# A graph layer on one core: x loaded into the accumulator, bias written into a table, index bounds spread by TensorE, scatters without a bounds check

### What is the reference?

```python
h = jnp.maximum(_layernorm(x, axis=-1), 0.0)          # x: 6250 x 128
msg_x = norm[:, None] * h[col]                        # 206,250 edges; col = dst, sorted
agg   = segment_sum(msg_x, row, num_segments=6250)    # row = src, not sorted
agg_e = segment_sum(norm[:, None] * edge_attr, row)   # edge_attr: 206,250 x 32
out   = x + concatenate([agg, agg_e], axis=1) @ W + b # W: 160 x 128
```

### What does the change do?

- x is loaded straight into the accumulator `xb_sb`, and GpSimd's addition of x and bias goes. The bias is repeated into `b_rows`, and the first of the three tables is initialized with it instead of with zeros.
- The bounds of dst are no longer written to DRAM and read back to all partitions. VectorE puts them on diagonals, and TensorE multiplies these by ones into PSUM; the reductions come after the statistics of part 1 instead of part 0.
- The tables get 128 more rows. A repeated source gets the index `NP + partition` (one of those rows) instead of one past the bound, and the scatters of the main pass carry no bounds check and set no bound register.
- Negation of the mean and the root go to ScalarE (the 1e-5 as its bias), the root ahead of h. Some loads and the writes of the tables are issued in another order.

```diff
-    tables = [nc.dram_tensor(f"table{r}", (NP, F), F32).ap() for r in range(TABLES)]
+    tables = [nc.dram_tensor(f"table{r}", (NP + P, F), F32).ap() for r in range(TABLES)]
...
-        x_sb = area_x[:].rearrange("p (t f) -> p t f", f=F)
...
+        x_sb = xb_sb
...
+        ends_ps = [TC_ps[:, 0:3 * P], R_ps[:, 2 * 512:2 * 512 + 3 * P]]
+        diag = area_x[:, 0:6 * P].rearrange("p (a c) -> p a c", c=P)
+        ones_f = area_x[:, 6 * P:7 * P]
...
-            sp.wait_ge(ends_set, 2)
-            for a in range(2):
-                sp.dma_start(ends_dram[a, 0:P].unsqueeze(1), ends[:, a, 0:1]).then_inc(ends_out, 16)
-                sp.dma_start(ends_dram[a, P:P + NG].rearrange("(p r) -> p r", r=2), ends[0:HALF_NG, a, 1:3]).then_inc(ends_out, 16)
...
-            sp.wait_ge(ends_out, 64)
-            sp.dma_start(ends_bc[:].rearrange("p a g -> p (a g)"), ends_dram.rearrange("a g -> (a g)").partition_broadcast(P)).then_inc(ends_in, 16)
...
-            def clear_table(r):
-                flat = tables[r].rearrange("n f -> (n f)").rearrange("(p h c) -> p h c", p=P, h=8)
+            def start_table(r):
+
+                if r == 0:
+                    act.wait_ge(b_rows_set, 1)
+                    flat = tables[r][0:NP, :].rearrange("n f -> (n f)").rearrange("(p h c) -> p h c", p=P, h=NT // 7)
+                    act.dma_start(flat, b_rows[:].rearrange("p t f -> p (t f)").unsqueeze(1).to_broadcast([P, NT // 7, 7 * F])).then_inc(table_set[r], 16)
+                    return
+                flat = tables[r][0:NP, :].rearrange("n f -> (n f)").rearrange("(p h c) -> p h c", p=P, h=8)
                 act.dma_start(flat, zeros[:].unsqueeze(1).to_broadcast([P, 8, ZCOL])).then_inc(table_set[r], 16)
+
+            def roots(i):
+
+                t0, t1 = cuts[i], cuts[i + 1]
+                act.wait_ge(mean_set, i + 1)
+                act.activation(minus_mean[:, t0:t1], mv[:, t0:t1, 0], ACT.Copy, scale=-1.0).then_inc(minus_set, 1)
+                act.activation(sigma[:, t0:t1], mv[:, t0:t1, 1], ACT.Sqrt, bias=eps[:, 0:1]).then_inc(sigma_set, 1)
...
                 if q == 1:
-                    clear_table(0)
-                if q == 4:
-                    clear_table(1)
+                    start_table(0)
+                if q == 2:
+                    start_table(1)
                 if q == 9:
-                    clear_table(2)
+                    start_table(2)
...
             pool.wait_ge(b_in, 16)
-            for i in range(4):
-                if i == 1:
-                    pool.wait_ge(src_in, 48)
-                    for r in range(2):
-                        last = pool.tensor_copy(src_by_chunk[:, r, :].rearrange("g (k j) -> g k j", k=CH), src_g[:, r, :].rearrange("g (j k) -> g k j", k=CH))
-                    last.then_inc(by_chunk_set, 1)
-                pool.wait_ge(x_in[i], loads_x(i))
-                t0, t1 = cuts[i], cuts[i + 1]
-                last = pool.tensor_tensor(xb_sb[:, t0:t1, :], x_sb[:, t0:t1, :], b_sb[:].unsqueeze(1).to_broadcast([P, t1 - t0, F]), ALU.add)
-            last.then_inc(x_bias_set, 1)
+            pool.tensor_copy(b_rows[:], b_sb[:].unsqueeze(1).to_broadcast([P, 7, F])).then_inc(b_rows_set, 1)
+            pool.wait_ge(src_in, 48)
+            for r in range(2):
+                last = pool.tensor_copy(src_by_chunk[:, r, :].rearrange("g (k j) -> g k j", k=CH), src_g[:, r, :].rearrange("g (j k) -> g k j", k=CH))
+            last.then_inc(by_chunk_set, 1)
...
-                        pool.reg_alu(bound, pool.zero_reg, N - 1, ALU.add)
-                        pool.indirect_dma_start(
-                            tables[r], bass.IndirectOffsetOnAxis(index[:, s, k:k + 1], 0),
-                            rows[:, s, k, 0:F], None, bounds_check=bound, oob_is_err=False,
-                            compute_op=ALU.add, engine_sem=sent if k == CH - 1 else None).then_inc(table_done[r], 16)
+                        to, of = bass.IndirectOffsetOnAxis(index[:, s, k:k + 1], 0), rows[:, s, k, 0:F]
+                        over = sent if k == CH - 1 else None
+                        if in_main[0]:
+                            pool.indirect_dma_start(tables[r], to, of, None, compute_op=ALU.add, engine_sem=over).then_inc(table_done[r], 16)
...
-            dve.memset(never[:], float(NEVER))
+            dve.memset(ones_f, 1.0)
+            dve.memset(ends_f[:], 0.0)
+            dve.tensor_scalar(never[:], part_no[:], float(NP), None, ALU.add)
...
+            def spread_ends():
+
+                dve.wait_ge(dst_in, 64)
+                for a, op in enumerate((ALU.min, ALU.max)):
+                    dve.tensor_reduce(ends[:, a, 0:1], dst_r[:], AX.X, op)
+                    last = dve.tensor_reduce(ends[0:HALF_NG, a, 1:3], dst_s[:], AX.X, op)
+                small(last)
+                dve.tensor_copy(ends_f[:, :, 0:1], ends[:, :, 0:1])
+                small(dve.tensor_copy(ends_f[0:HALF_NG, :, 1:3], ends[0:HALF_NG, :, 1:3]))
+                dve.tensor_tensor(diag[:], ident[:].unsqueeze(1).to_broadcast([P, 6, P]),
+                                  ends_f[:].rearrange("p a c -> p (a c)").unsqueeze(2).to_broadcast([P, 6, P]), ALU.mult).then_inc(diag_set, 1)
...
-                dve.tensor_scalar(minus_mean[:, tiles[0]:tiles[-1] + 1], mv[:, tiles[0]:tiles[-1] + 1, 0], -1.0, None, ALU.mult).then_inc(mean_set, 1)
-                dve.tensor_scalar(var_eps[:, tiles[0]:tiles[-1] + 1], mv[:, tiles[0]:tiles[-1] + 1, 1], 1e-5, None, ALU.add).then_inc(var_set, 1)
-                if i == 0:
-                    dve.wait_ge(dst_in, 64)
...
+                last.then_inc(mean_set, 1)
                 if i >= 1:
-                    normalize(i - 1)
+                    reciprocals(i - 1)
+                    for q in quads_of(i - 1):
+                        normalize(q)
+                if i == 1:
+                    spread_ends()
...
-                dve.tensor_tensor(index[:, s, :], later[:, s, :], src_s[:, s, :], ALU.add).then_inc(index_set, 1)
+                dve.tensor_tensor(index[:, s, :], later[:, s, :], src_s[:, s, :], ALU.max).then_inc(index_set, 1)
...
+                if q == 3:
+                    pe.wait_ge(diag_set, 1)
+                    for a in range(2):
+                        pe.matmul(ends_ps[a], ones_f, diag[:, 3 * a:3 * a + 3, :].rearrange("p a c -> p (a c)"), start=True, stop=True).then_inc(ends_ready, 1)
```

More of the change, by code:

```diff
@@ L14 @@
 P = 128
-NEVER = 8192
 TABLES = 3
@@ L70, in gnn_kernel @@
     src_dram = nc.dram_tensor("src_by_chunk_rows", (NG * GROUP,), F32).ap()
-    ends_dram = nc.dram_tensor("ends_of_parts", (2, P + NG), I32).ap()
     ctx = ExitStack()
@@ L116, in gnn_kernel @@
         xb_sb = sb("xb_sb", [P, NT, F], F32)
+        x_sb = xb_sb
         b_sb = sb("b_sb", [P, F], F32)
+        b_rows = sb("b_rows", [P, 7, F], F32)
+        eps = sb("eps", [P, 1], F32)
         wx_sb = sb("wx_sb", [F, F], F32)
@@ L131, in gnn_kernel @@
         ends = sb("ends", [P, 2, 3], I32)
-        ends_bc = sb("ends_bc", [P, 2, P + NG], I32)
+        ends_f = sb("ends_f", [P, 2, 3], F32)
         base0 = sb("base0", [P, BASES], F32)
@@ L213, in gnn_kernel @@
         ends_set = sem("ends_set")
-        ends_out = sem("ends_out")
-        ends_in = sem("ends_in")
         chain = sem("chain")
@@ L221, in gnn_kernel @@
         w_out = sem("w_out")
-        x_bias_set = sem("x_bias_set")
+        b_rows_set = sem("b_rows_set")
+        minus_set = sem("minus_set")
+        diag_set = sem("diag_set")
+        ends_ready = sem("ends_ready")
         slots_set = sem("slots_set")
@@ L225, in gnn_kernel @@
         mean_set = sem("mean_set")
-        var_set = sem("var_set")
         h_set = sem("h_set")
@@ L284, in gnn_kernel @@
         O_added = sem("O_added")
-        CONSTS = 9
+        CONSTS = 10
         AFTER = 3
@@ L406, in _ @@
             load_edges(0, 0)
+            sp.wait_ge(zeros_set, 1)
+            sp.dma_start(g_dram[NP:NP + P, :], zeros[:, 0:F]).then_inc(g_out, 16)
+            load_edge_weights()
+            load_edges(1, 1)
+            load_redges(1, 1)
             sp.wait_ge(by_chunk_set, 1)
             sp.dma_start(src_dram.rearrange("(g c) -> g c", c=2 * GROUP), src_by_chunk.rearrange("g r c -> g (r c)")).then_inc(by_chunk_out, 16)
-            sp.wait_ge(ends_set, 2)
-            for a in range(2):
-                sp.dma_start(ends_dram[a, 0:P].unsqueeze(1), ends[:, a, 0:1]).then_inc(ends_out, 16)
-                sp.dma_start(ends_dram[a, P:P + NG].rearrange("(p r) -> p r", r=2), ends[0:HALF_NG, a, 1:3]).then_inc(ends_out, 16)
-            sp.wait_ge(zeros_set, 1)
-            sp.dma_start(g_dram[NP:NP + P, :], zeros[:, 0:F]).then_inc(g_out, 16)
-            sp.wait_ge(ends_out, 64)
-            sp.dma_start(ends_bc[:].rearrange("p a g -> p (a g)"), ends_dram.rearrange("a g -> (a g)").partition_broadcast(P)).then_inc(ends_in, 16)
-            load_edge_weights()
-            load_edges(1, 1)
             sp.wait_ge(by_chunk_out, 16)
@@ L421, in _ @@
```

(75 more changed lines are left out.)

### What does the profiler show before the change?

One profiled execution on the slowest core, in us unless ns is written; L12 is line 12 of the kernel. 1 busy time (PEld: TensorE's weight loads), 2 busy tenths in 40 slices (PEclk: granted clock), 3 DMA queues, 4 the chain that ended last, 5 costly groups with the idle time before them and its releaser, 6 DMA issues.

```text
span 2077.1 us, 44348 instructions
## 1 busy us (share of the span) xinstructions
PE 1737.6 (84%) x14437; PEld 1541.0 (74%) x14437; DVE 1775.3 (85%) x4543; ACT 1085.2 (52%) x2584; POOL 1660.6 (80%) x999
## 2 busy tenths in 40 slices
PE   3588888888888898888888888888898888889871
PEld 2477777877777787777777877777787777778761
DVE  7689888888888898888888888888888888888754
ACT  3455555555555555555555555555555555555520
POOL 4288888888888888888888888888888888888881
PEclk9799999999999999999999999999999999999975
DMA  8755555555555555555555555555555555555437
GB/s 224 237 93 93 83 85 90 76 90 86 82 84 92 82 85 85 84 92 83 83 85 90 76 93 85 83 91 83 82 77 93 83 83 94 82 75 86 56 35 255
DMA packets 302226, 196.94 MB, mean 95 GB/s; under 512 B 111012, under 2 KB 268981, under 8 KB 301480
## 3 DMA queue, kind: packets, MB, share of 16 engines
q0 software_dynamic: 139968, 63.11, 32.7%
q1 hardware_dynamic: 157132, 116.60, 21.1%
q10 hardware_dynamic: 4890, 14.29, 1.9%
HBM read 114.20 MB, written 80.31 MB: 94 GB/s over the span
## 4 chain that ended last, share of the span: by engine, by line
PE 49%; DVE 20%; DMA 11%; issue 10%; POOL 7%; ACT 1%; SPq 1%; ACTq 0%; POOLq 0%; DVEq 0%
PE Mr_ps L1101 14%; PE Or_ps L1111 12%; DMA table<-area_g,index 9%; DVE area_x L865 8%; PE R_ps L1078 7%; POOL table L691 7%; PE Ys_ps L1053 6%; PE Ms_ps L1043 6%; DVE OH L851 2%; PE TC_ps L1092 2%; DVE xb_sb L873 2%; DVE area_x L856 2%; DVE rank L837 1%; DVE area_g L793 1%; DMA area_g<-table 1%
## 5 line engine op out<-in xcount | busy, mean ns | idle before, releaser
L691 POOL DMA_INDIRECT table<-area_g,index x972 | 1636.8, 1684 | 359.6 <-issue 222.2
L1101 PE MATMUL Mr_ps<-area_x 125*128 125x128 f32 x3136 | 471.9, 289 | 207.4 <-DVE area_x L865 204.2
L1101 PEld LDWEIGHTS Mr_ps<-area_x 125*128 125x128 f32 x3136 | 391.9, 193 | 304.4 <-DVE area_x L865 291.1
L873 DVE TENSOR_TENSOR xb_sb<-xb_sb,Or_ps 128x384 f32<-128x384 f32 (+1 forms) x480 | 281.8, 587 | 233.3 <-PE Or_ps L1111 229.6
L1111 PE MATMUL Or_ps<-G_r,area_x 128*128 128x128 f32 x3136 | 446.4, 281 | 16.1 <-DVE xb_sb L873 16.1
L865 DVE SCALAR_TENSOR_TENSOR area_x<-ramp,area_x 125x128 f32<-125x128 f32 x1568 | 451.7, 346 | 0.0
L1078 PE MATMUL R_ps<-OH,pay 128*101 128x512 bf16 (+1 forms) x1920 | 439.4, 337 | 3.2 <-DVE OH L851 2.4
L578 ACT COPY area_x<-Mr_ps 128x384 f32<-128x384 f32 (+1 forms) x480 | 244.1, 508 | 337.1 <-PE Mr_ps L1101 330.8
L1111 PEld LDWEIGHTS Or_ps<-G_r,area_x 128*128 128x128 f32 x3136 | 393.5, 194 | 18.6 <-issue 18.6
L851 DVE TENSOR_SCALAR OH<-wide,pos,valid 128x1226 bf16<-128x1226 f16 x640 | 391.3, 612 | 0.1
L549 ACT COPY area_g<-Ys_ps 128x387 f32<-128x387 f32 x324 | 156.3, 482 | 400.4 <-DMA table<-area_g,index 318.8
(11 more groups left out here) (114 smaller groups left out, 1017.6 us busy)
## 6 DMA issues: line engine op xcount, KB each, us to landing
src_bc<-src_by_chunk_rows SPq DMA_DIRECT2D x162, 384.0 KB
ea_s<-in_edge_attr_dram SPq DMA_DIRECT2D x162, 96.0 KB
table<-area_g,index POOLq DMA_INDIRECT x972
ea_r<-in_edge_attr_dram SPq DMA_DIRECT2D x32, 320.0 KB
table<-zeros ACTq DMA_DIRECT2D x3, 3136.0 KB, 15.5
G_s<-g_rows SPq DMA_DIRECT2D x162, 32.0 KB, 3.6
area_h<-table SPq DMA_DIRECT2D x7, 448.0 KB, 8.2
area_x<-table SPq DMA_DIRECT2D x7, 448.0 KB, 9.3
```

The source lines that it names most:

```text
L691: pool.indirect_dma_start(tables[r], bass.IndirectOffsetOnAxis(index[:, s, k:k + 1], 0), rows[:, s, k, 0:F], None, bounds_check=bound, oob ...
L873: dve.tensor_tensor(xb_sb[:, h0:h0 + k, :], xb_sb[:, h0:h0 + k, :], Or_ps[:, 0:k * P].rearrange("p (k c) -> p k c", c=P), ALU.add).then_in ...
L1101: last = pe.matmul(Mr_ps[:, i * P:(i + 1) * P], XT[0:SLOTS, (par + s) % 2, h0 + i - HIS[s], 0:P], LW[0:SLOTS, (par + 1 + j) % 2, i, :], st ...
```

### How long did it take before?

| | us |
|---|---|
| median of three (lowest, highest) | 2072.11 (2068.8, 2074.93) |
| profiled execution | 2078.99 |
| span of its profile | 2077.1 |

### What was predicted before the run?

GpSimd's scatters were taken to bound the kernel's long middle. 2072 us less 49 us for 972 cheaper scatters and 12 us ahead of the loop gave 2011 us, range 1930 to 2062.

### Faster or slower?

Run time went down by 1.2%.

The kernel after takes 2046.60 us (median of 4, 2044.45 to 2048.54) against 2073.52 us (median of 4): a ratio of 0.9876, 95% interval 0.9859 to 0.9893, 27 us less. The forecast was 2011 us, 61 us less, with a range of 1930 to 2062.

The account below looks back on a forecast made before the run.

Parts of the forecast that it names:

- The 49 us: Loop of scatters: 972 scatters, each 0.05 us cheaper without check and register operation, bring the end 49 us earlier.
- GpSimd sets the pace of the loop: Long middle: GpSimd bounds it, 972 scatters 2.00 us apart, nearly every gap a fixed cost of the scatter.
- 12% of slack: Loop between TensorE and VectorE: 88% busy, so it takes over only once scatters have become cheaper by that room.
- the 146 us: Loop of scatters: saving if each got 0.15 us cheaper, allowed only in part by slack on TensorE and VectorE.
- a scatter gets 0.05 us cheaper: Each scatter in the loop: dropping check and register operation saves an assumed 3% of 2.00 us; no row prices either.
- the spare rows cost nothing: Scatters in the loop: about one more written row per scatter, taken as free; rival 0.05 us dearer, 2109 us, slower 0.04.
- GpSimd's additions held VectorE's negation of the mean for 12 us: Ahead of the loop: minus_mean lasts 12.34 us until GpSimd's additions end; without them about 12 us leave this chain.
- the new way of the bounds as neutral: Ahead of the loop: VectorE's 3.58 us wait for dst goes, a few small operations and a product come; 12 us in all.

Follow-up runs that it names:

- The same scatter part: Kernel before with only the scatters changed (no check, no register operation, spare rows for repeated sources): 2062.49 us, ratio 0.9959.

### Why was the prediction right in direction and wrong in size?

**Main cause.** The kernel got 27 us faster (2073.5 to 2046.6 us) by two things of about equal weight. The stage ahead of the first scatter got 14.5 us shorter, because x no longer passes through additions on GpSimd and, at the same time, the bounds of dst no longer pass through DRAM; the first of these alone gave nothing (first scatter at 92.3 us instead of 88.2). The loop of scatters got 14.7 us shorter in the profiled executions, for the most part because the register operation ahead of each scatter went. With check and register operation put back, the changed kernel took 2059.7 us and its loop 1935.8 us; with the check put back and the register set once, 2047.1 us and 1926.8 us. So the operation cost 12.6 us of time and 9.0 us of profiled loop, and the check nothing that shows.

**The term that failed.** The sum was 2072 - 49 - 12 us. The 49 us were 972 scatters, each cheaper by an assumed 0.05 us (called 3% of 2.00 us, which would be 0.06). The loop gave 14.7 us, 0.015 us a scatter. The price was too high, and the room that it was to be taken from was not there, as the next paragraphs show. The wide range, 1930 to 2062 us, held the result all the same.

**That GpSimd sets the pace of the loop: right, but by little.** Its scatters followed each other with a fixed gap of 0.30 us, and ScalarE waited for them 128 times, 318.8 us in all. But a turn of 30 scatters took 59.89 us on average, and when scatters sent half their rows, so that ScalarE never waited for one, it still took 59.36 us. GpSimd was slower than the rest by 0.5 us in 60. In the changed kernel the two limits nearly meet: a turn takes 59.41 us, and all but 5.3 us of GpSimd's 1928.2 us of loop are scatters and plain gaps.

**That TensorE and VectorE had 12% of slack: wrong.** The prediction read their 88% of busy time as room to speed up once scatters are cheaper. With half the rows they were as busy, 882 and 891 of 1000 us, and the turn was 59.4 us: their idle time is waiting for each other (in the kernel before VectorE waited 229.6 us for products to add, TensorE 204.2 us for VectorE's weights), and the cheaper scatters of that run did not remove it. The most that any saving on the scatter could give was 32 turns x 0.53 = 17 us. The forecast of 49 us, and still more the 146 us it held possible in part, lay beyond this bound.

**That a scatter gets 0.05 us cheaper by dropping check and register operation: wrong in kind.** The shortest scatter took 1538 ns before and 1546 after, the gap was 0.30 us in both. The check costs nothing that shows. The register operation is hidden as well, except where the scatter waits for the previous one on the same table to land: there the start comes later. In the changed kernel 41 scatters started over 0.32 us after the one before with check and register operation back and 9 with the check alone, 9.7 us of extra gap, and the loop differed by 9.0 us. The traces show the reason: with the register set each time the wait stands at the register operation, and a late scatter started 0.75 us after the landing; with it set once the wait stands at the scatter, which started 0.27 us after it. The operation without a scatter that reads its register could not be tried, since it was dropped from the program. The Trainium skill, Perfetto Trace Analysis, section "DMA Instruction — SWDGE (GPSIMD)", has such an instruction sit in a wait queue while the sequencer goes on to the next; the 0.27 us against 0.75 us agree with that, and no row shows the queue.

**That the spare rows cost nothing: as far as the runs show, right.** The kernel before with only x and bias changed skips repeated rows, and its loop took 1935.6 us; the changed kernel with check and register operation back writes them, and its loop took 1935.8 us. These are one execution each, and the two kernels differ in the first stage too.

**That GpSimd's additions held VectorE's negation of the mean for 12 us, and about 12 us would go: the size was near (14.5), the reason half of it, so the size was partly luck.** In the kernel before this small operation lasted 12.34 us and ended with the additions. With the additions gone and the bounds still going through DRAM, it lasted 1.28 us, again until a GpSimd operation (2.99 us of copies) ended. So the hold is real. But that kernel, with x and bias changed alone, started its first scatter at 92.3 us instead of 88.2: the writes of the tables moved forward together with the mean, and the small writes of the bounds landed 21.35 us after the last of them was issued (before, they were read back after 9.4 us), so that VectorE waited 15.09 us for bounds. The prediction counted the new way of the bounds as neutral; without a new way for them the gain on VectorE did not become a gain of the stage. In the whole change, g's rows could be sent to DRAM 10 us earlier, and VectorE went on at 58.0 instead of 71.9 us. On the hold, the Trainium skill, SBUF — State Buffer, section "Who interferes with whom", says that the two engines share a pair of ports and that, where VectorE's instruction needs this pair, the one that issues second waits for the whole of the other's instruction. The trace agrees that VectorE's operation ended only with GpSimd's work, in both kernels; in the kernel before it waited through three additions in a row (12.57 us), where the page speaks of one instruction, and no row shows which ports were used.

**What stays open.** The same scatter part brought 9 us in the kernel before (2071.1 to 2062.5 us) and 13 us on top of the rest of the change, while the loops in the profiled executions differ by 13.6 us (1942.9 to 1929.3) and 7.6 us (1935.8 to 1928.2). With x and bias changed alone, check and register operation still there, the loop was 7 us shorter than before as well (1935.6 us), with scatters of 1628.0 us in all instead of 1636.8. Either this part of the change shortens the scatters, or the profiled execution of before, 8 us above the median of 15 later ones, was a long one; no run settles it. In the first stage no run has the new way of the bounds alone, nor separates the negation and root on ScalarE and the order of the loads and table writes, so the split of the 14.5 us among them isn't shown.

### What carries over to other kernels?

Busy time of 88% on two engines that wait for each other isn't slack: before giving a bottleneck's whole saving to the end, make the bottleneck cheap in a throwaway kernel and see the period of the rest. A fixed cost per instruction may be hidden entirely but for the few times when the instruction waits; look at the distribution of gaps, not at their usual size. A register that a scatter reads is better set once, ahead of the loop, than between a wait and the scatter. And when a stall goes, ask what it had been keeping apart: here bulk writes moved forward onto a small round trip through DRAM.

### What was unexpected of the hardware?

- A scatter of 64 rows took 1401 ns at the shortest, one of 128 rows 1538 ns: half of the rows saved 137 ns of its time on GpSimd.
- Small writes of bounds, issued just behind the start of a 3136 KB write to DRAM, landed 21.35 us after the last was issued; issued 10 us ahead of the first such write, they were read back after 9.4 us.
- A check of the index against a register added nothing to 972 scatters (1546 ns with it and without).
- A register operation of 32 ns between a wait and a scatter put the scatter's start 0.75 us after the landing it waited for, against 0.27 us when the wait stood at the scatter.
